# One-hot matrices of an edge sort and of an edge count in 16-bit pairs, and the order of the first splits

**Trace summary.** The page is one execution under the profiler, slowest core; times in us unless marked ns, Lnnn a source line. Parts: engine busy times, 40 slices in busy tenths (PEclk is TensorE's granted clock), DMA queues, the critical chain, the costliest instruction groups (busy, mean ns, idle before and its releaser), DMA issues.

```text
span 871.7 us, 12030 instructions
## 1 busy us (share of the span) xinstructions
PE 785.7 (90%) x3566; PEld 600.5 (69%) x3566; DVE 698.3 (80%) x1253; ACT 542.8 (62%) x1034; POOL 284.5 (33%) x230
## 2 busy tenths in 40 slices
PE   2979799899789889988998999999999999999895
PEld 2657565477467668766777877786777867778674
DVE  7999856799966968887898788977889878997635
ACT  2298213566563422646897678877788677864646
POOL 3000387777300000016760068400863028710000
PEclk9989999999989999998999999999999999999998
DMA  5423246788472340416993199822996249942001
GB/s 118 119 69 104 72 135 191 222 255 253 144 262 95 109 132 1 130 64 169 221 228 115 36 228 225 210 91 79 230 228 158 86 126 211 233 103 69 26 6 54
DMA packets 61330, 122.12 MB, mean 140 GB/s; under 512 B 9097, under 2 KB 22699, under 8 KB 61270
## 3 DMA queue, kind: packets, MB, share of 16 engines
q0 software_dynamic: 22096, 52.18, 27.1%
q1 hardware_dynamic: 39173, 69.17, 25.2%
HBM read 105.60 MB, written 15.73 MB: 139 GB/s over the span
## 4 chain that ended last, share of the span: by engine, by line
PE 60%; DVE 22%; ACT 11%; DMA 4%; issue 3%; POOL 0%; SPq 0%; ACTq 0%; DVEq 0%; POOLq 0%
PE ps L712 12%; PE ps L1046 10%; PE ps L1030 7%; PE ps L1085 7%; PE ps L1070 6%; DVE z_parts L1962 5%; PE ps L820 4%; PE ps L965 3%; PE ps L911 3%; DVE gathered_parts L1709 2%; DVE w L1469 2%; PE ps L704 2%; ACT slot_recs L1149 2%; ACT queued L1301 2%; PE ps L849 2%
## 5 line engine op out<-in xcount | busy, mean ns | idle before, releaser
L680 POOL DMA_INDIRECT queued<-node_rows,srci x92 | 145.5, 1581 | 192.3 <-DMA node_rows<-work 152.9
L1046 PE MATMUL ps<-z_parts,onehot_dst 128*125 128x512 f32 x664 | 190.7, 399 | 2.8 <-DVE z_parts L1962 1.6
L712 PE MATMUL ps<-w,xT 128*125 128x512 f32 x660 | 169.9, 410 | 4.2 <-DVE w L1469 3.1
L1962 DVE SCALAR_TENSOR_TENSOR z_parts<-ps,z_parts 128x512 fp32r<-128x512 f32 x216 | 146.4, 689 | 27.4 <-ACT z_parts L1361 22.4
L1361 ACT ACTIVATE z_parts<-ps 128x512 fp32r<-128x512 f32 x216 | 128.1, 597 | 45.4 <-PE ps L1030 36.9
L712 PEld LDWEIGHTS ps<-w,xT 128*125 128x125 f32 x660 | 125.7, 194 | 35.7 <-issue 5.5
L1046 PEld LDWEIGHTS ps<-z_parts,onehot_dst 128*125 128x125 f32 x664 | 120.3, 186 | 42.4 <-issue 15.0
L1030 PE MATMUL ps<-x_parts,gather_lhs 128*128 x408 | 129.1, 398 | 0.5 <-DVE z_parts L1962 0.5
L1030 PEld LDWEIGHTS ps<-x_parts,gather_lhs 128*128 128x128 f32 x408 | 76.4, 188 | 19.9 <-issue 2.5
L1962 DVE SCALAR_TENSOR_TENSOR z_parts<-queued,z_parts 128x512 fp32r<-128x512 f32 x116 | 79.6, 686 | 7.2 <-ACT z_parts L1361 6.8
L674 POOL DMA_INDIRECT gathered<-rel_rows,rowi x75 | 77.8, 1038 | 22.9 <-issue 21.3
(11 more groups left out here) (285 smaller groups left out, 1125.0 us busy)
## 6 DMA issues: line engine op xcount, KB each, us to landing
w_stage<-in_weights SPq DMA_DIRECT2D x88, 256.0 KB, 3.8
onehot_dst<-onehot_rows SPq DMA_DIRECT2D x80, 250.0 KB, 5.2
onehot_rows<-onehot_dst SPq DMA_DIRECT2D x20, 250.0 KB, 2.4
gather_lhs<-edge_src_rows SPq DMA_DIRECT2D x8, 432.0 KB, 8.3
node_rows<-work SPq DMA_DIRECT2D x20, 160.0 KB, 1.9
queued<-node_rows,srci POOLq DMA_INDIRECT x116, 6.6
node_rows<-work SPq DMA_DIRECT2D x20, 90.0 KB, 2.0
rel_rows<-rel_rows_out SPq DMA_DIRECT2D x10, 160.0 KB, 1.9
```

Source lines behind the costliest of these rows:

```text
L680: gp.indirect_dma_start(Q[k % QR][:, :], None, xb_d, row, compute_op=ALU.add)\
L712: mm = pe.matmul(ps[0:R, bank, :], lt[:, a, k, n * R:(n + 1) * R], w[:, b, k, :], start=first and k == 0 and (a, b) == THREE[0], stop=last ...
L1046: mm = pe.matmul(psf[0:R, bass.ds(d, D)], S[:, j // SK % SR, j % SK, :], Z[:, g % ZR, a, :], start=False, stop=False, skip_group_check=True)
L1962: v.scalar_tensor_tensor(out=Z[:, g % ZR, LO, :], in0=of, scalar=0.0, in1=Z[:, g % ZR, HI, :].bitcast(F32), op0=ALU.max, op1=ALU.subtract) ...
```

**Timings so far.**

- median of 3 runs: 872.49 us (870.45 to 872.97)
- the profiled execution's own time: 873.43 us
- its span: 871.7 us
- TensorE (PE) busy over the span: 785.7 us, 90%
- VectorE (DVE) busy: 698.3 us, 80%
- ScalarE (ACT) busy: 542.8 us, 62%
- 40 to 50 us: PE / DVE / ACT busy, granted clock: 4.88 / 9.43 / 7.03 us, 0.84
- 60 to 70 us: 8.91 / 8.68 / 9.96 us, 1.00
- 80 to 90 us: 9.10 / 7.50 / 7.43 us, 1.00
- 100 to 110 us: 5.68 / 10.00 / 1.03 us, 0.74
- 120 to 140 us (of 20): 19.29 / 10.26 / 3.09 us, 1.00

**Computes.**

```python
def _L0_gnn_ref(x, W_rel, b_rel, W_self, b_self, edge_src, edge_dst, edge_type, node_type):
    xr = jnp.einsum('nd,rde->rne', x, W_rel)
    msg = xr[edge_type, edge_src] + b_rel[edge_type]
    agg = jax.ops.segment_sum(msg, edge_dst, num_segments=N_NODES)
    xs = jnp.einsum('nd,tde->tne', x, W_self)
    h_self = xs[node_type, jnp.arange(N_NODES)] + b_self[node_type]
    return jax.nn.relu(h_self + agg)
...
# later layers use the same edges: segment_sum(x[src], dst) with counts, and
# messages relu(x[src] + edge_weight * We + be)
```

**Modification.** Slot numbers, record values, one-hots and records are kept in 16 bits (float16 or bfloat16), with two chunks interleaved in the innermost dimension. The weight is cut in three bfloat16 parts instead of two float32r ones, so a chunk has five moving columns groups instead of four, of two types, and so two matmuls instead of one. VectorE makes the first weight part in every group and the second in groups 0, 2, 3, 4, 6, 7; ScalarE makes the rest. The one-hots of the counts are made in the same paired layout. The first two row tiles are transposed before the prefix sums, and their splits and that of `w0` go ahead of the ranks; the load of `w0` is issued after those of the bias rows. The split of `w3` goes before the wait for the records.

```diff
-VEC_W = (3, 5, 7)
+VEC_W = (0, 2, 3, 4, 6, 7)
...
-        OHL = at(l_at, 0, "slot_low", [EP, 2, SG, P], F32R)
-        EQ = at(l_at, 10240, "slot_high", [EP, 2, SG, TE])
-        RH = [at(l_at, 16896 + 13312 * i, f"slot_recs{i}", [EP, SG, NREC, TE], F32R) for i in range(2)]
+        OHL = at(l_at, 0, "slot_low", [EP, 2, SG // 2, P, 2], BF16)
+        EQ = at(l_at, 10240, "slot_high", [EP, 2, SG // 2, TE, 2], BF16)
+        RV = [at(l_at, 16896 + 3328 * i, f"slot_values{i}", [EP, SG // 2, 2, TE, 2], F16) for i in range(2)]
+        RWT = [at(l_at, 23552 + 4992 * i, f"slot_weights{i}", [EP, SG // 2, 3, TE, 2], BF16) for i in range(2)]
...
             pe.wait_ge(consts, 10)
+            pe.wait_ge(x_in, 16 * len(ROWS))
+            for n in range(2):
+                transposes(n, B[0:R, n, :])
             pe.wait_ge(tot_made, 1)
...
             def slot_group(g):
...
+                if g == 0:
+                    zeros(7)
                 for c in range(SG):
-                    mm = pe.matmul(ps[:, 7, 0:NREC * TE], OHL[:, g % 2, c, :],
-                                   RH[g % 2][:, c, :, :].rearrange("p a t -> p (a t)"),
-                                   start=g == 0 and c == 0, stop=g == NSG - 1 and c == SG - 1)
+                    pe.matmul(ps[:, 7, 0:2 * TE], OHL[:, g % 2, c // 2, :, c % 2], RV[g % 2][:, c // 2, :, :, c % 2],
+                              start=False, stop=False, skip_group_check=True)
+                    mm = pe.matmul(ps[:, 7, 2 * TE:5 * TE], OHL[:, g % 2, c // 2, :, c % 2],
+                                   RWT[g % 2][:, c // 2, :, :, c % 2], start=False, stop=False, skip_group_check=True)
+                if g == NSG - 1:
+                    mm = close(7)
                 mm.then_inc(so_used, 1)
...
-                for a in ((LO,) if g in VEC_W else (HI, LO)):
+                for a in ((2,) if g in VEC_W else (1, 2)):
                     for c in range(SG):
-                        ins = nc.scalar.activation(RH[g % 2][:, c, 2 + a, :], EQ[:, g % 2, c, :], ACT.Copy,
-                                                   scale=wparts[:, a, g * SG + c:g * SG + c + 1].bitcast(F32))
+                        ins = nc.scalar.activation(RWT[g % 2][:, c // 2, a, :, c % 2], EQ[:, g % 2, c // 2, :, c % 2],
+                                                   ACT.Copy, scale=wparts[:, a, g * SG + c:g * SG + c + 1])
...
+            w_highs(3)
             for q in range(NSG - 1, 2 * NT):
                 rel_copy(1 + q // NT, q % NT)
...
-            act.wait_ge(y_done, NREL * NT)
-            w_highs(3)
...
+            v.wait_ge(rows_hi, 1)
+            v.tensor_tensor(RWL, RW, RWH.bitcast(F32), ALU.subtract).then_inc(rows_split, 1)
+            for n in range(2):
+                tr_low(n, XT, n, n + 1)
+            w_lows(0)
...
-            for n in range(NT):
+            for n in range(2, NT):
                 tr_low(n, XT, n, n + 1)
-            v.wait_ge(rows_hi, 1)
-            v.tensor_tensor(RWL, RW, RWH.bitcast(F32), ALU.subtract).then_inc(rows_split, 1)
-            w_lows(0)
...
+            def per_slot(of, g, n):
+                return of[:, g * SG:(g + 1) * SG].rearrange("p (q m) -> p q m", m=2).unsqueeze(2)\
+                    .broadcast_to([EP, SG // 2, n, 2])
...
-                v.tensor_tensor(OHL[:, g % 2, :, :], iota1[0:EP, 0:P].unsqueeze(1).broadcast_to([EP, SG, P]),
-                                lohi[:, 0, c].unsqueeze(2).broadcast_to([EP, SG, P]), ALU.is_equal)
+                v.tensor_tensor(OHL[:, g % 2, :, :, :],
+                                iota2[0:EP, 0:P, :].unsqueeze(1).broadcast_to([EP, SG // 2, P, 2]),
+                                per_slot(lohi[:, 0, :], g, P), ALU.is_equal)
                 if g + 1 < NSG:
                     slot_high(g + 1)
+                for a in ((0, 1) if g in VEC_W else (0,)):
+                    v.tensor_tensor(RWT[g % 2][:, :, a, :, :], EQ[:, g % 2, :, :, :],
+                                    per_slot(wbits[:, a, :], g, TE), ALU.mult)
                 for i in range(2):
-                    ins = v.tensor_tensor(RH[g % 2][:, :, i, :], EQ[:, g % 2, :, :],
-                                          val[:, i, c].unsqueeze(2).broadcast_to([EP, SG, TE]), ALU.mult)
-                if g in VEC_W:
-                    ins = v.tensor_tensor(RH[g % 2][:, :, 2, :], EQ[:, g % 2, :, :],
-                                          wparts[:, HI, c].bitcast(F32).unsqueeze(2).broadcast_to([EP, SG, TE]), ALU.mult)
+                    ins = v.tensor_tensor(RV[g % 2][:, :, i, :, :], EQ[:, g % 2, :, :, :],
+                                          per_slot(val[:, i, :], g, TE), ALU.mult)
                 ins.then_inc(so_val, 1)
...
             for g in range(6, NSG):
                 slot_onehots(g)
 
+            w_lows(3)
             v.wait_ge(so_used, NSG)
...
-                for to, of in ((SS, slf), (SD, dlf)):
-                    ins = v.tensor_tensor(to[:, g % 2, :, :], iotar.unsqueeze(1).broadcast_to([P, CG, P]),
-                                          of[:, g * CG:(g + 1) * CG].unsqueeze(2).broadcast_to([P, CG, P]),
-                                          ALU.is_equal)
+                for to, of in ((SS, slh), (SD, dlh)):
+                    ins = v.tensor_tensor(to[:, g % 2, :, :, :], local_ids(CG), per_tile(of, g * CG, CG), ALU.is_equal)
...
             for g in range(NCF):
-                if g == 2:
-                    w_lows(3)
                 count_onehots(g)
```

More of the change, by code:

```diff
@@ L46 @@
 QL = 10
-NREC = 4
-VEC_W = (3, 5, 7)
+VEC_W = (0, 2, 3, 4, 6, 7)
 RL = 4
@@ L173, in build @@
         bk = early("bk", [EP, EC])
-        val = early("record_values", [EP, 2, EC])
-        wparts = early("weight_parts", [EP, 2, EC], F32R)
+        val = early("record_values", [EP, 2, EC], F16)
+        wparts = early("weight_parts", [EP, 3, EC])
+        wbits = early("weight_parts_b", [EP, 3, EC], BF16)
         slot = early("slot", [EP, EC])
         ti = early("ti", [EP, 2, EC], I32)
-        lohi = early("lohi", [EP, 2, EC])
+        lohi = early("lohi", [EP, 2, EC], F16)
         tri = early("tri", [EP, P])
@@ L181, in build @@
         iota_b = early("iota_b", [P, NB])
-        iota_t = early("iota_t", [P, TE])
         pe1 = early("prefix", [P, 2, NB + 1])
@@ L212, in build @@
         AT = at(a_at, 0, "adjT", [P, 2, APAD], F32R)[:, :, 0:NT * N].rearrange("p a (s n) -> p a s n", s=NT)
-        SD = at(a_at, 0, "onehot_dst_b", [P, 2, CG, P], BF16)
-        SDL = at(a_at, 4 * CG * P, "onehot_dst_rest", [P, 2, CL, P], BF16)
+        SD = at(a_at, 0, "onehot_dst_b", [P, 2, CG // 2, P, 2], BF16)
+        SDL = at(a_at, 4 * CG * P, "onehot_dst_rest", [P, 2, CL // 2, P, 2], BF16)
         assert 4 * P * (CG + CL) <= APAD * 4
@@ L226, in build @@
         WEB = at(l_at, TF * P * 4 + 2048 * (QL + 1), "we_rows", [P, D])
-        SS = at(l_at, 0, "onehot_src_b", [P, 2, CG, P], BF16)
+        SS = at(l_at, 0, "onehot_src_b", [P, 2, CG // 2, P, 2], BF16)
         SSL = at(l_at, 4 * CG * P, "onehot_src_rest", [P, 2, CL, NT * P], BF16)
@@ L278, in build @@
         iota1 = sb("iota1", [P, P + 1])
-        iotar = iota1[:, 1:P + 1]
         d_at = region("degree_region", 2560)
@@ L282, in build @@
         iota5 = at(d_at, 0, "iota5", [P, NT * P], F16)
+        iota2 = at(d_at, 1280, "iota_pairs", [P, P + 1, 2], F16)
+        slh = at(d_at, 1824, "slf_half", [P, TE + 1], F16)
+        dlh = at(d_at, 2016, "dlf_half", [P, TE + 1], F16)
         nmr = sb("nmr", [P, 2 * NT])
@@ L359, in build @@
         wp_hi = sem("weight_parts_hi")
+        wp_low = sem("weight_parts_low")
         agg_done = sem("agg_done")
@@ L513, in _ @@
                 sp.dma_start(B[lo:hi, :, :], x.rearrange("(n p) d -> p n d", p=R)[lo:hi, :, :]).then_inc(x_in, 16)
-            w_load(0)
             r0 = 0
@@ L518, in _ @@
                 r0 += k
+            w_load(0)
             sp.dma_start(eps1[:, :], eps.broadcast_to([P, NL2])).then_inc(small_in, 16)
@@ L646, in _ @@
                              pattern=[[0, 1]], channel_multiplier=1).then_inc(consts, 1)
-            gp.iota(iota_t[:, :], [[1, TE]], base=0, channel_multiplier=0,
+            gp.iota(iota2[:, :, :], [[1, P + 1], [0, 2]], base=0, channel_multiplier=0,
                     allow_small_or_imprecise_dtypes=True).then_inc(consts, 1)
@@ L753, in _ @@
             pe.matmul(ps[:, 7, NB:2 * NB], ones[:, :], run[:, :, EC - 1], start=True, stop=True).then_inc(pre_made, 1)
-            pe.wait_ge(x_in, 16 * len(ROWS))
-            for n in range(NT):
+            for n in range(2, NT):
                 transposes(n, B[0:R, n, :])
@@ L838, in _ @@
                     first_fill(t)
-                    mm = pe.matmul(psf[:, bass.ds(bucket_at.of(t), P)], SS[:, g % 2, k, :], SD[:, g % 2, k, :],
+                    mm = pe.matmul(psf[:, bass.ds(bucket_at.of(t), P)], SS[:, g % 2, k // 2, :, k % 2],
+                                   SD[:, g % 2, k // 2, :, k % 2],
```

(67 more changed lines are left out.)

**Effect.** Change in run time: -0.73%.

The changed kernel takes 866.07 us (median of 6, 863.02 to 870.41) against 872.73 us of the kernel before (median of 6, 870.01 to 876.65); the ratio is 0.9927 with a 95% interval of 0.9902 to 0.9952. It is 6.7 us or 0.7% faster. The profiled execution took 863.98 us, its span is 862.2 us, 9.5 us under the span before: more than the medians differ, so the trace shows a good execution of the change.

What follows compares the result with a forecast made beforehand. The prediction took VectorE to bound the front up to about 42 us and TensorE to set the pace from then on. Slot stage 2 plus counts 5 made 7 us gained, so 865.5 us, range 858 to 872.

Steps and rivals of the forecast that it cites:

- The two waits that were to go: The first slot group's wait for twenty ScalarE scalings, and TensorE's wait in the counts for w3's split and one-hots.
- The front: Up to about 42 us, bound by VectorE: the new order starts relation products earlier, ranks end unchanged; counted as nothing.
- The start of the slot groups: First slot group: ScalarE's scalings take 2.6 us instead of 5.2, the one-hot halves from 0.94; start about 3 us sooner.
- The factor of two for VectorE's 16-bit operands: VectorE's one-hots: 16-bit operands go at twice the rate, read from 640 float16 elements at about 0.33 us back to back.
- The slot stage as a whole: Relation tiles alternating with slot groups, paced by TensorE: about 2 us gained, net of the costlier paired matmuls.
- 2.4 us of waits: Inside the slot stage's periods: waits mostly vanish, 6 x 0.4 = 2.4 us.
- The two matmuls in place of one: Each slot-stage chunk: a pair takes 0.20 to 0.26 us against 0.17, so 8 groups lose 2 to 6 us.
- The count stage: Counts: with w3's split and the one-hots moved ahead, about 3 us of waiting and 2 of slow clock go.
- faster count one-hots give nothing beyond the first product: Remaining counts: bound by TensorE, they gain nothing from faster one-hots.
- That what follows shifts with it: Everything after the counts: it shifts along with the summed gain of 7 us.

**Why the prediction was right.**

The forecast was 865.5 us and the time is 866.07: 7 us were forecast and 6.7 came. The two waits that were to go did go, but that the sum came out so close is luck: two errors nearly cancelled. The stages gave 10.6 us in the trace, not 7, and part of that did not reach the end.

- **The front.** It was said that only the order of VectorE's work changes and that the ranks end when they did. That held: the ranks end within 0.5 us of before, and with the old order put back the slot stage starts at 46.15 us against 46.12. Counting nothing was 1.25 us too little: with the old order the stretch in which TensorE's clock is low falls on the first slot group (clock 0.66 from 45 to 50 us), with the new one on a relation tile ahead of it (0.53 from 40 to 45 us), behind which TensorE waits for VectorE anyway.
- **The start of the slot groups.** About 3 us were forecast, since ScalarE was to do ten scalings ahead of the first group instead of twenty, and 2.8 came (48.90 to 46.12 us). With the twenty scalings left on ScalarE and all operands in 16 bits, the stage started at 48.04 us, so the scalings are 1.9 of the 2.8; the rest stands ahead of them, as they began at 42.66 us there and at 43.56 before. What the first group waits for has changed, which was not foreseen: ScalarE's ten are done at 45.1 us, VectorE's record values at 46.07. The factor of two for VectorE's 16-bit operands was read from an operation with one tensor as its source (its 0.33 us back to back are 0.30 in the trace); the one-hots compare two, and got 1.8 (1487 to 820 ns) and 1.9 (2540 to 1347 ns).
- **The slot stage as a whole.** About 2 us were forecast, and 5.0 came against the kernel before (97.19 to 92.20 us), 4.4 against the kernel with the old sort alone put back. Behind the start, 2.4 us of waits were to go, and 2.4 went: 2.7 us for ScalarE's and VectorE's records became 0.3. The two matmuls in place of one were to cost 2 to 6 us (the prices given make it 2.4 to 7.2) and cost some 2.2, eight times the 0.28 us by which a tile and a group got longer. The term that the sum left out is the slow clock on the first group and the tile behind it, 2.1 us, though the group's 3.10 us stood beside the 1.72 of a later one in the rows used. In the changed kernel it is gone from both; with the old order of the front, the old sort or the twenty scalings put back, each alone, the first group was slow again (2.9, 3.1 and 3.3 us). 2.8 + 2.4 + 2.1 less 2.2 is 5.1.
- **The count stage.** 3 us of waiting and 2 of slow clock were forecast; between the end of the relation products and the counts' copy-out the trace has 3.4 and 2.2. That faster count one-hots give nothing beyond the first product was right, but the gain belongs to both moves: with only the split of w3 put back the counts leave 3.5 us later, with only the one-hots back in 32 bits 3.9, with both 5.9, and the median of that kernel is 871.08 us, 5.0 above the changed one, which was measured at another time, and some 4 above the two single ones (867.34 and 866.94). Either one left undone is followed by some 2 us of slow products. That the wait brings them is not shown: with the old order of the front alone put back the products were slow without a wait, and the counts left 1.5 us later for it. Nor do these figures reach the end: some 60 us behind the counts the single ones are 1.7 and 1.9 us behind the changed kernel, and both together 3.9.
- **That what follows shifts with it.** This is the step that failed in part. The kernel was 10.8 us ahead at the second run of self products and 8.6 us ahead about 30 us later; at the end of the profiled executions it was 9.5, by the medians 6.7. The first loss is seen in the granted clock.

The stretches of 5 us where the clock fell (columns: PE, PEld, DVE, ACT and POOL busy, granted clock, DMA share, GB/s), of the kernel before:

```profile
105.00:110.00 5.00, 3.25 (x10) 2.04 (x11) 5.00 (x5) 0.00 (x0) 5.00 (x1) 0.50 0.65 204
110.00:115.00 5.00, 4.41 (x25) 2.87 (x24) 5.00 (x11) 0.69 (x1) 5.00 (x1) 0.84 0.02 6
...
165.00:170.00 5.00, 3.06 (x7) 1.71 (x7) 5.00 (x9) 2.34 (x4) 3.78 (x5) 0.66 0.91 304
```

and of the changed kernel:

```profile
105.00:110.00 5.00, 4.41 (x27) 2.69 (x26) 0.48 (x2) 0.69 (x1) 3.78 (x5) 1.00 0.70 210
...
155.00:160.00 5.00, 3.30 (x8) 1.82 (x9) 5.00 (x9) 1.77 (x3) 3.78 (x4) 0.73 0.93 297
160.00:165.00 5.00, 5.00 (x14) 3.83 (x14) 2.76 (x5) 1.73 (x3) 3.79 (x4) 0.59 0.85 283
```

Before, the clock falls to 0.50, the lower level of 1.2 GHz, just as the products with w3 begin behind a wait of 2.1 us; changed, it stays at 1.00 there. Both kernels then idle in part behind VectorE, before the second run of self products, and both see the clock fall. In the kernel before that falls on the last matmuls ahead of the run, and its first three products take 0.97 us; in the changed kernel it lasts into the run, and they take 1.64 and 1.28 us. That is 2 us lost. Why it falls where it does is open, and each kernel has one trace: of the three kernels whose first products ran fast, the changed one and the one with the old sort had a slow second run, and the one with the scalings left on ScalarE had not; all five with slow first products had a fast second run. What became of the rest between 9.5 us in one pair of traces and 6.7 in the medians was not traced; the executions of the changed kernel spread over 7.4 us.

The main cause of the measured gain is thus that TensorE no longer waits at two places early in the kernel: for ScalarE's scaled records (6.5 us of waits became 0.3; with the old sort put back the relation products end 4.4 us later, with 2.6 us of slow clock among it, against the 2.2 that the pairs cost) and for VectorE ahead of the first products with w3 (3.4 us less between the last relation product and the first with w3, and 2.2 us of slow clock behind it). In the slot stage the 16-bit pairs moved nothing until VectorE used the time that they free to take scalings from ScalarE (97.52 against 97.19 us); in the count stage they and the moved split were both needed.

**What to carry to other kernels.**

When an operation gets cheaper on one engine, look for the work that the room lets you take from the engine that others wait for: here the faster one-hots of the slot stage gained nothing until VectorE took ten of ScalarE's twenty scalings in the first group, and the groups with twenty went from five to two. Where two short pieces of work stand one behind the other in front of TensorE, removing either leaves a wait, and what stands behind a short wait in slow matmuls can be more than the wait itself (0.8 us of waiting, 2.4 us of slow products), though the wait need not be its cause. Look for rows of the same work with two prices, as 3.10 and 1.72 us for a slot group here: one of them may be the clock, and an edit that only reorders work can move it. Price a changed matmul from start to start, in a stretch that TensorE itself bounds.

**What the runs showed of the hardware.**

Strided 16-bit operands cost TensorE nothing that shows beyond their columns: with every second element of the one-hot as weights and of the records as moving data, a pair of 166 and 249 columns followed the next every 0.187 us, against 0.151 us from start to start for one float32r matmul of 332 columns. Both are 0.45 ns a column.

GpSimd's first gather of the message rows, an indirect DMA whose issue takes 0.95 us later on, took 16.61 us before and 1.56 after. The lines of GpSimd's timeline, of the kernel before and then the changed one:

```profile
101.14 16.61 POOL L674 DMA_INDIRECT w<-rel_rows,rowi  x1 [92.74 <-DMA rel_rows<-x_cur]
```

```profile
96.18 1.56 POOL L677 DMA_INDIRECT w<-rel_rows,rowi  x1 [86.50 <-DMA rel_rows<-x_cur]
```

In the kernel before VectorE runs without a pause until 116.83 us, and the gather ends at 117.75, 0.92 us behind it. In the changed kernel VectorE pauses at 96.81, and the gather ends at 97.74, 0.93 us behind. With the split of w3 put back it took 11.03 us, with the one-hots in 32 bits 14.23, with both 16.62, each ending 0.92 us behind VectorE's last operation ahead of a pause. The Trainium skill, "SBUF — State Buffer", section "SBUF: two separate sides", says that VectorE and GpSimd share a port pair by an exclusive lock and that a DMA issued by GpSimd can starve for it. The traces agree for the first gather in that it waits for VectorE, though it is held over a whole series of VectorE's operations, but not for the later ones: in the changed kernel gathers are issued in 0.95 to 1.07 us beside 16-bit one-hots of VectorE. That the earlier gather moved the time is not shown, and little could come of it: in the kernel before, ScalarE waited 0.3 us in all for gathered data.
